# Last expert layer: row lists made for two experts and four tiles at a time, and row fetches that start by pairs of experts

### What does this kernel compute?

```python
def _L3_ffn_ref(x, Wg, W1, W2, W3):
    ...
    n = b * t
    capacity = max(1, int(CAPACITY_FACTOR * n / e))
    x_flat = x.reshape(n, c)
    scores = (x_flat @ Wg.T).T
    top_vals, token_idx = jax.lax.top_k(scores, capacity)
    token_w = jax.nn.softmax(top_vals, axis=-1)
    xg = x_flat[token_idx]
    h = jax.nn.silu(jnp.einsum('eic,ehc->eih', xg, W1)) * jnp.einsum('eic,ehc->eih', xg, W3)
    y = jnp.einsum('eih,ech->eic', h, W2) * token_w[..., None]
    out = jnp.zeros_like(x_flat).at[token_idx.reshape(-1)].add(y.reshape(-1, c))
    return out.reshape(b, t, c)
```

### Which lines change?

The 32 indicators are kept in number and size, but each now covers four tiles and two experts instead of one tile and eight experts (the table of numbers is repeated 2 times instead of 8, and the inner run of an operand is 2 elements instead of 8). They come in four groups, one for each pair of experts, of 8 indicators. Each group has its own 64 products, in PSUM banks 7 and 5 in turn, its own copy out, its own `place`, and its own three weighing steps. The first fetch waits for the first pair's `place` only. On TensorE the products of the fourth group come after the first expert's `w1` and `w3` products, and on VectorE the fourth group's copy and weighing come after the first expert's gating products. The sum of the softmax is asked for after the second group.

```diff
@@ -1808,7 +1808,7 @@
     f.back, f.rest, f.slot = r.many(3, 256)
     f.parts = [r.get(128).bitcast(BF16) for _ in range(3)]
     f.lo, f.hi = (r.get(128).bitcast(BF16) for _ in range(2))
-    f.nlo, f.nhi, f.ntile = r.get(512).bitcast(BF16), r.get(16).bitcast(BF16), r.get(512).bitcast(BF16)
+    f.nlo, f.nhi, f.ntile = r.get(128).bitcast(BF16), r.get(16).bitcast(BF16), r.get(512).bitcast(BF16)
     f.own = r.get(1)
     f.is_hi, f.planes = r.get(512).bitcast(BF16), r.get(5 * 512).bitcast(BF16)
     f.V = [f.planes[:, 1024 * v:1024 * v + 1024] for v in range(5)]
@@ -1829,7 +1829,7 @@
     f.s = sems(k, "f", logits=1, gexp=1, gated=16, lifted=16, silu=16, hidden=16, down=8)
     f.s |= again(k, "soft", by_pool=("gather", 2), by_dve=("sel", 4), by_pe=("mT", 3), stored=("mb", 1))
     f.s |= sems(k, "p", asked=COUNTS + 3, answered=COUNTS + 3, shifted=1, numbers=1, numbered=1, turned=16, taken=16, split=1,
-                spread=1, one=NT, found=NT, place=1, ys=8)
+                spread=1, one=NT, found=NT, place=4, ys=8)
     nth = lambda n, i: Sig(f.s[n].sem, f.s[n].base + i)
     f.s |= {"spread_out": nth("by_pool", 0), "built": nth("by_pool", 1)}
     f.s |= {"placed": nth("by_dve", 0), "peaked": nth("by_dve", 1), "top": nth("by_dve", 2), "edged": nth("by_dve", 3)}
@@ -1912,17 +1912,25 @@
     e.wait_ge(*s["numbered"](1))
     e.wait_ge(*s["spread"](1))
     planes = f.planes.rearrange("p (v t h e) -> p v t h e", v=5, h=4, e=8)
-    for i in range(NT):
-        one = f.is_lo[i % 8].rearrange("p (n e) -> p n e", e=8)
-        e.wait_ge(*s["one"](i + 1))
-        for x in range(8):
-            done(e.matmul(k.bank[7][:, 20 * x:20 * x + 20], one[:, :, x], planes[:, :, i, :, x],
-                          start=(i == 0 and x == 0), stop=(i == NT - 1 and x == 7)), s["found"], x == 7)
-        if i == 8:
-            e.wait_ge(*s["asked"](COUNTS + 3))
-            e.matmul(k.bank[6][:, 0:8], k.C["ones"], f.c8, start=True, stop=True).then_inc(s["answered"].sem, 1)
-    e.wait_ge(*s["place"](1))
+
+    def lists(g):
+        past(e, s["place"], g - 1)
+        for m in range(8):
+            one = f.is_lo[m].rearrange("p (t n e) -> p t n e", t=4, e=2)
+            e.wait_ge(*s["one"](8 * g + m + 1))
+            for t in range(4):
+                for x in range(2):
+                    done(e.matmul(k.bank[(7, 5)[g % 2]][:, 20 * x:20 * x + 20], one[:, t, :, x],
+                                  planes[:, :, 4 * m + t, :, 2 * g + x], start=(m + t + x == 0),
+                                  stop=(m == 7 and t == 3 and x == 1)), s["found"], t == 3 and x == 1)
+
+    lists(0)
+    lists(1)
+    e.wait_ge(*s["asked"](COUNTS + 3))
+    e.matmul(k.bank[6][:, 0:8], k.C["ones"], f.c8, start=True, stop=True).then_inc(s["answered"].sem, 1)
+    lists(2)
     for x in range(8):
+        e.wait_ge(*s["place"](min(x + 2, 4)))
         e.wait_ge(f.d_in[x % 3], 64 * (x // 3 + 1))
         past(e, s["taken"], x + 7)
         for j in range(4):
@@ -1936,6 +1944,8 @@
             past(e, s["hidden"], u - 1)
             e.matmul(k.bank[2 * (u % 2) + 1][:, :], w["w3"][:, 128 * u:128 * u + 128], f.xT[x % 2], start=True,
                      stop=True).then_inc(s["lifted"].sem, 1)
+        if x == 0:
+            lists(3)
         e.wait_ge(*s["hidden"](2 * x + 2))
         past(e, s["ys"], x - 1)
         for j in range(4):
@@ -1965,7 +1975,7 @@
     e.activation(f.E0, f.E0, ACT.Exp, bias=0.0, scale=1.0).then_inc(s["gexp"].sem, 1)
     number = k.bank[7][:, 0:128]
     e.wait_ge(*s["numbers"](1))
-    e.activation(f.nlo.rearrange("p (n e) -> p n e", e=8), bc(number, 8), ACT.Copy, bias=0.0, scale=1.0)
+    e.activation(f.nlo.rearrange("p (n e) -> p n e", e=2), bc(number, 2), ACT.Copy, bias=0.0, scale=1.0)
     e.activation(f.nhi.rearrange("p (n e) -> p n e", e=8), bc(number[:, 0:4], 8), ACT.Copy, bias=0.0, scale=1.0)
     e.activation(f.ntile.rearrange("p (n e) -> p n e", e=32), bc(number[:, 0:32], 32), ACT.Copy, bias=0.0, scale=128.0)
     e.activation(f.own, k.bank[7][:, 128:129], ACT.Copy, bias=0.0, scale=1.0).then_inc(s["numbered"].sem, 1)
@@ -2084,36 +2094,62 @@
             m.then_inc(s["spread"].sem, 1)
         else:
             c_.then(m)
-    for i in range(NT):
-        past(q, s["found"], i - 7)
-        q.tensor_tensor(v3(f.is_lo[i % 8], 8), v3(f.nlo, 8),
-                        f.lo[:, 8 * i:8 * i + 8].unsqueeze(1).broadcast_to([P, 128, 8]),
-                        ALU.is_equal).then_inc(s["one"].sem, 1)
-        if i == 3:
-            c_.then(q.tensor_tensor(A, E0, B, ALU.mult))
-            c_.hold(q)
-            q.tensor_reduce(c8, e_t(A), AX, ALU.add).then_inc(s["asked"].sem, 1)
-        if i == 20:
-            q.wait_ge(*s["answered"](COUNTS + 3))
-            c_.then(q.reciprocal(need, k.bank[6][:, 0:8]))
-    q.wait_ge(*s["found"](NT))
-    c_.then(q.tensor_copy(f.sums, k.bank[7][:, 0:160]))
-    c_.hold(q)
+    lo = f.lo.rearrange("p (m t e) -> p m t e", t=4, e=8)
     v4 = f.sums.rearrange("p (e v h) -> p e v h", v=5, h=4)
     x4 = lambda ap: ap.rearrange("p (e h) -> p e h", h=4)
-    q.tensor_tensor(x4(f.idx.bitcast(I32)), v4[:, :, 0], v4[:, :, 1], ALU.add).then_inc(s["place"].sem, 1)
-    c_.then(q.tensor_tensor(x4(f.wt), v4[:, :, 2], v4[:, :, 3], ALU.add))
+
+    def ones(g, ms):
+        for m in ms:
+            past(q, s["found"], 8 * (g - 1) + m + 1)
+            q.tensor_tensor(f.is_lo[m].rearrange("p (t n e) -> p t n e", t=4, e=2),
+                            f.nlo.rearrange("p (n e) -> p n e", e=2).unsqueeze(1).broadcast_to([P, 4, 128, 2]),
+                            lo[:, m, :, 2 * g:2 * g + 2].unsqueeze(2).broadcast_to([P, 4, 128, 2]),
+                            ALU.is_equal).then_inc(s["one"].sem, 1)
+
+    def place(g):
+        pair = slice(2 * g, 2 * g + 2)
+        q.wait_ge(*s["found"](8 * g + 8))
+        c_.then(q.tensor_copy(f.sums[:, 40 * g:40 * g + 40], k.bank[(7, 5)[g % 2]][:, 0:40]))
+        c_.hold(q)
+        q.tensor_tensor(x4(f.idx.bitcast(I32))[:, pair], v4[:, pair, 0], v4[:, pair, 1], ALU.add).then_inc(s["place"].sem, 1)
+
+    def weigh(g):
+        pair = slice(2 * g, 2 * g + 2)
+        wt = x4(f.wt)[:, pair]
+        c_.then(q.tensor_tensor(wt, v4[:, pair, 2], v4[:, pair, 3], ALU.add))
+        c_.hold(q)
+        c_.then(q.tensor_tensor(wt, wt, v4[:, pair, 4], ALU.add))
+        c_.hold(q)
+        c_.then(q.tensor_tensor(wt, wt, bc(need[:, pair], 4), ALU.mult))
+        c_.hold(q)
+
+    ones(0, range(8))
+    ones(1, range(2))
+    place(0)
+    ones(1, range(2, 8))
+    c_.then(q.tensor_tensor(A, E0, B, ALU.mult))
     c_.hold(q)
-    c_.then(q.tensor_tensor(x4(f.wt), x4(f.wt), v4[:, :, 4], ALU.add))
-    c_.hold(q)
-    c_.then(q.tensor_tensor(x4(f.wt), x4(f.wt), bc(need, 4), ALU.mult))
-    c_.hold(q)
+    q.tensor_reduce(c8, e_t(A), AX, ALU.add).then_inc(s["asked"].sem, 1)
+    ones(2, range(2))
+    q.wait_ge(*s["answered"](COUNTS + 3))
+    c_.then(q.reciprocal(need, k.bank[6][:, 0:8]))
+    place(1)
+    ones(2, range(2, 8))
+    weigh(0)
+    ones(3, range(2))
+    place(2)
+    ones(3, range(2, 8))
+    weigh(1)
+    weigh(2)
     for x in range(8):
         for u in (2 * x, 2 * x + 1):
             q.wait_ge(*s["silu"](u + 1))
             q.wait_ge(*s["lifted"](u + 1))
             past(q, s["down"], x - 1)
             q.tensor_tensor(f.h[u % 4], k.bank[2 * (u % 2) + 1][:, :], f.sil[u % 3], ALU.mult).then_inc(s["hidden"].sem, 1)
+        if x == 0:
+            place(3)
+            weigh(3)
         q.wait_ge(*s["down"](x + 1))
         if x >= 2:
             q.wait_ge(f.d_add, 64 * (x - 1))
@@ -2173,12 +2209,12 @@
     idx = f.idx.bitcast(U32)
 
     def fetch(n):
+        e.wait_ge(*s["place"](n // 2 + 1))
         past(e, s["ys"], n - 2)
         for j in range(4):
             e.indirect_dma_start(f.xg[n % 3][:, 256 * j:256 * j + 256], None, f.hrow[:, :],
                                  bass.IndirectOffsetOnAxis(ap=idx[:, 4 * n + j:4 * n + j + 1], axis=0)).then_inc(f.d_in[n % 3], 16)
 
-    e.wait_ge(*s["place"](1))
     e.wait_ge(f.d_row, 48)
     for x in range(3):
         fetch(x)
```

### Where does the old version spend its time?

The page is one execution under the profiler, slowest core; times in us unless marked ns, Lnnn a source line. Parts: engine busy times, 40 slices in busy tenths (PEclk is TensorE's granted clock), DMA queues, the critical chain, the costliest instruction groups (busy, mean ns, idle before and its releaser), DMA issues.

```text
span 3850.2 us, 93867 instructions
## 1 busy us (share of the span) xinstructions
PE 3530.7 (92%) x32902; PEld 2469.6 (64%) x32902; DVE 3045.3 (79%) x11258; ACT 2231.3 (58%) x6991; POOL 1445.6 (38%) x1750
## 2 busy tenths in 40 slices
PE   7999999999999989899989969989878999899865
PEld 6888888888888866666644433335555666555543
DVE  7888888888888866677779967767886777788761
ACT  5888888889888842267654434433333222377621
POOL 2554555555555510145448845520000000222117
PEclk9999999999999989989989989999988999799967
DMA  3000000000000012210000000000000000000023
GB/s 131 3 3 3 3 3 3 3 2 3 3 3 3 3 57 86 67 67 2 2 1 1 0 11 0 1 1 1 1 1 34 1 1 1 24 11 2 22 62 50
DMA packets 30899, 64.60 MB, mean 17 GB/s; under 512 B 3424, under 2 KB 19808, under 8 KB 29152
## 3 DMA queue, kind: packets, MB, share of 16 engines
q1 hardware_dynamic: 24288, 52.29, 3.9%
q0 software_dynamic: 6144, 6.30, 1.0%
HBM read 49.93 MB, written 8.65 MB: 15 GB/s over the span
## 4 chain that ended last, share of the span: by engine, by line
PE 70%; DVE 17%; ACT 5%; issue 5%; POOL 2%; DMA 1%; DVEq 0%; POOLq 0%; ACTq 0%; SPq 0%
PE ps L176 9%; PE ps L536 8%; PE ps L496 7%; PE ps L473 6%; PE ps L520 6%; PE ps L1679 3%; PE ps L1650 3%; PE ps L1648 3%; PE ps L2318 3%; PE ps L2305 2%; DVE gbbc L2357 2%; PE ps L1019 2%; DVE gbbc L2346 2%; DVE gbbc L2352 2%; PE ps L983 2%
## 5 line engine op out<-in xcount | busy, mean ns | idle before, releaser
L741 ACT ACTIVATE T<-T 128x128 f32<-128x128 f32 x1024 | 396.8, 397 | 8.9 <-DVE T L662 8.9
L741 ACT ACTIVATE W<-T 128x128 f32<-128x128 f32 x1024 | 397.2, 399 | 1.3 <-DVE T L662 1.3
L642 DVE CUSTOM_DVE_ANT_0 T<-ps,C 128x128 f32<-128x128 f32 x1536 | 381.7, 286 | 0.0
L652 DVE COPY_PREDICATED W<-gbbc,ps 128x512 f32<-128x512 int32 x512 | 342.8, 722 | 3.1 <-PE ps L176 2.6
L536 PE MATMUL ps<-W,gbbc 64*64 64x128 f32 (+1 forms) x6912 | 316.4, 311 | 2.1 <-DVE W L652 1.2
L496 PE MATMUL ps<-T 64*64 64x192 f32 (+2 forms) x8192 | 313.3, 290 | 4.2 <-DVE T L642 4.1
L176 PE MATMUL ps<-C,T 128*128 128x128 f32 (+1 forms) x1620 | 261.7, 298 | 49.9 <-DVE T L307 19.0
L1246 POOL TENSOR_TENSOR QK<-T,QK 128x512 fp32r<-128x512 f32 x128 | 161.9, 1274 | 380.4 <-ACT T L1206 264.0
L496 PEld LDWEIGHTS ps<-T 64*64 64x64 f32 x8192 | 254.4, 133 | 78.0 <-issue 45.5
L536 PEld LDWEIGHTS ps<-W,gbbc 64*64 64x64 f32 x6912 | 280.4, 133 | 24.8 <-PE ps L536 19.3
L832 POOL TENSOR_TENSOR W<-W,T 128x512 f32<-128x512 f32 x256 | 260.8, 1040 | 78.2 <-DVE T L669 78.2
(11 more groups left out here) (427 smaller groups left out, 8787.0 us busy)
## 6 DMA issues: line engine op xcount, KB each, us to landing
T<-crow_dram SPq DMA_DIRECT2D x128, 128.0 KB, 3.0
W<-in_l1f_dram SPq DMA_DIRECT2D x1, 6152.0 KB, 18.0
W<-in_l0a_dram SPq DMA_DIRECT2D x1, 5172.5 KB, 25.4
W<-in_l2f_dram SPq DMA_DIRECT2D x1, 3160.0 KB, 10.3
W<-in_l3f_dram SPq DMA_DIRECT2D x1, 3076.0 KB, 10.7
W<-in_sm_dram SPq DMA_DIRECT2D x1, 2729.0 KB, 9.0
W<-in_l0f_dram SPq DMA_DIRECT2D x1, 2256.0 KB, 30.2
X<-in_x_dram SPq DMA_DIRECT2D x1, 2048.0 KB, 7.7
```

Of the source, the lines that this page charges most:

```text
L642: done(e.tensor_tensor_reduce(sm[:, at:at + 128], src, m, 1.0, -3.0e38, ALU.add, ALU.max, mx[:, col:col + 1]), s["masked"], x == (3 if ban ...
L652: e.copy_predicated(a.PT[t % 2][:, 512 + 512 * j:1024 + 512 * j].rearrange("p (h w) -> p h w", h=4), is_.unsqueeze(1).broadcast_to([P, 4, ...
L741: done(e.activation(a.Pr[i % 4][:, at:at + w_], a.Sm[i % 2][:, at:at + w_], ACT.Exp, bias=a.ngs[i % 4][:, c:c + 1], scale=a.scale, accum_o ...
```

### How fast was the old version?

| what | us |
| --- | --- |
| median of 3 executions | 3859.81 (3853.47 to 3871.5) |
| profiled execution, its own time | 3851.95 |
| span of the profile | 3850.2 |
| 32 indicators on VectorE (L2089), from the first to the last | 3713.66 to 3734.07 |
| first row fetch on GpSimd (L2178) | 3735.68 |
| first add to the output on GpSimd (L2191) | 3754.75 |

### What was expected?

VectorE's list making, then GpSimd's nearly full queue, set the end; only the first add's lead counts. Outputs 5 us earlier, perhaps 7, taken as 6 off the median of 3859.8, gave 3854 us, range 3845 to 3864 us.

### What happened to the run time?

The edit hardly moved the run time (-0.29%).

| | kernel before | changed kernel |
| --- | --- | --- |
| median of 12 executions | 3857.59 us (3850.46 to 3871.5) | 3844.43 us (3836.91 to 3856.91) |
| ratio, 95% interval | | 0.9971 (0.9957 to 0.9985) |
| span of the profile | 3850.2 us | 3855.2 us |

The changed kernel is faster by 0.29% by the ratio, which on 3857.59 us is 11.2 us (5.8 to 16.6 us). The profiled execution of it, though, has a span 5 us longer than that of before. It enters the changed block 15.12 us later (first indicator at 3728.78 instead of 3713.66). Of the change only ScalarE's copy of the number table lies ahead of that point, 0.38 us instead of 1.02, and the first indicator comes 45.3 us behind the start of ScalarE's exponential before that copy in the changed kernel, 45.4 us in the kernel before. Each kernel has one profiled execution.

A forecast was written before the change was run, and what follows sets the result against it.

The forecast's parts named there:

- The later stretch keeps the gain: From the first add on, GpSimd's queue is nearly full, about 12.6 us an expert; not shortened, all later adds move along.
- The pace of the indicator: In VectorE's list making, an indicator takes about 0.61 us, the 32 of them about 20 us.
- The rival: On VectorE, indicators with two-element inner runs take 1.2 us; lists cost about 20 us more, kernel ends at 3867 us.
- The first pair's indices: In the list making, they come after about 10 indicators, near 3720.5, so first rows arrive long before TensorE is free.
- The end of the third group: Its list products end near 3732, after 24 indicators of 0.61 us plus 3.5; the first expert begins there, not at 3742.55.
- The fourth group inside the first expert: On TensorE, its 64 products sit inside the first expert's 10.2 us, at 0.083 us each 5.3 us.
- The sum: First expert's outputs ready for scaling near 3747.5 instead of 3752.8, 5 us earlier; 6 us taken off the median.
- hope for a quicker TensorE: In the first expert, the gain is perhaps 7 us instead of 5 if TensorE is quicker for having idled less.

### Why was the prediction right in direction and too small in size?

**The main cause.** The kernel became faster because the row fetches of the first two experts now run while the other lists are still being made. Before, TensorE sat idle for 7.75 us between the last list product and the first expert's transposes, since the first fetch was issued 22.0 us after the first indicator. Now it is issued after 7.3 us, and the transposes find their rows there. With the lists grouped but the fetch held to the end, the first add to the output came 43.86 us after the first indicator; with the fetch released early it came at 34.52 us. So the early fetch is worth 9.34 us. Putting the fourth group of products inside the first expert is worth 3.58 us more (to 30.94 us), and the grouping alone costs 2.77 us (43.86 against 41.09 us). The three add up to the measured 10.15 us, as steps from one kernel to the next must. The other way round, holding only the fetch back in the changed kernel gave 8.91 us back.

Each of these differences comes from one profile of each kernel and holds about 1 us of clock. The first expert's up products (its `w1` and `w3` products) start at a granted clock of 0.50, the lower level of 1.2 GHz, and end at 1.00, 2.4 GHz; when the clock rises differs. With the same work between its transposes and the first add the first expert took 12.20, 13.26 and 12.02 us at 0.78, 0.71 and 0.79, and with the fourth group inside it 14.35 and 13.31 us at 0.76 and 0.82. By the start of the transposes alone the early fetch is worth 8.10 us where the fourth group comes first (30.60 to 22.50 us), and 9.95 us in the changed order (26.54 to 16.59 us).

**The later stretch keeps the gain: right.** The prediction said that GpSimd's queue is nearly full from the first add on and is not shortened. The stretch from the first to the last add is 88.36 us in both kernels, and 88.1 to 88.3 us in three experiments that start it at other times. Each add occupies GpSimd for 1.58 us, each fetch for about 0.97 us, with 0.3 us around each.

**The pace of the indicator: right.** The prediction kept 0.61 us for an indicator whose inner run is two elements instead of eight. The trace has ten in 6.10 us. The rival, that an indicator with such short runs takes 1.2 us and the kernel slows to 3867 us, didn't come. The Trainium skill, VectorE: DVE Perf Modes, section "What auto-detection actually checks", says that the two-per-cycle mode of a two-input operation asks for 16-bit tensors with a step of one. By that rule both shapes keep the mode, and the trace agrees: 0.61 us for 1024 numbers a partition in both.

**The first pair's indices: right.** They were put 6.8 us after the first indicator; their sum began after 6.2 us and was there after 6.4, long before TensorE could use the rows.

**The end of the third group: too late by 1.7 us.** The prediction had 24 indicators plus 3.5 us of small steps, 18.3 us in all. The transposes started at 16.6 us. The last of the 24 indicators ends 16.2 us after the first began, so the steps between them are about 1.6 us, and the transposes start 0.4 us after it, behind the group's last products. The allowance of 3.5 us was too large.

**The fourth group inside the first expert: the step that failed.** The prediction priced its 64 products at 0.083 us each and added all 5.3 us to the first expert. Both parts were wrong. They took 2.56 us, 0.040 each, and a part of them filled a wait. The price was read from a row of the kernel before, 12 products in 1.00 us among the indicators. Two things are in that row. TensorE waited there for VectorE's next indicator after every eighth product: 184 products took 13.64 us, 0.074 each, eight to an indicator of 0.60 us, but when they had fallen behind the indicators for a moment they started 0.061 us apart (25 starts in 1.46 us). And the row has the old layout of the indicator. In the new layout they start about 0.04 us apart, and the clock isn't the reason. Here are the last eight products of the fourth group at a granted clock of 0.50, in the kernel that has this group ahead of the first expert, and the 64 of the changed kernel, with the stretch around them, at a granted clock of 1.00:

```profile
3729.65 0.48 PE L1923 MATMUL ps<-T,W 128*128 128x20 bf16 x8 [0.17 <-DVE W L2103]
```

```profile
3753.19 2.56 PE L1923 MATMUL ps<-T,W 128*128 128x20 bf16 x64
3753.19:3755.79 2.60, 2.60 (x67) 2.60 (x66) 0.69 (x1) 0.00 (x0) 0.00 (x0) 1.00 0.15 46
```

Products overlap, and one lasts 0.21 us in both. That leaves 0.27 us for seven steps from start to start at the low clock, 0.039 each, and 2.35 us for 63 steps at the high one, 0.037 each. What the layout has to do with it is said further on.

The first expert grew by 2.15 us from its transposes to the first add (12.20 to 14.35 us). The last two up products, the down products and the wait between them show where, before and after:

```profile
3747.90 1.07 PE L1934 MATMUL ps<-W 128*128 128x512 f32 x2
3748.80 1.02 PE L1937 MATMUL ps<-W 128*128 128x512 f32 x2
3750.68 2.05 PE L1944 MATMUL ps<-W 128*128 128x128 f32 x16 [0.85 <-DVE W L2116]
```

```profile
3750.72 1.77 PE L1942 MATMUL ps<-W 128*128 128x512 f32 x2
3752.33 1.02 PE L1945 MATMUL ps<-W 128*128 128x512 f32 x2
3753.46 0.69 DVE L2149 TENSOR_TENSOR W<-ps,T 128x512 f32<-128x512 f32 x1 [0.68 <-PE ps L1945]
3755.58 2.03 PE L1954 MATMUL ps<-W 128*128 128x128 f32 x16
```

Before, TensorE stood 0.85 us ahead of the down products, waiting for VectorE's second gating product. The fourth group's products now run in that gap, and the distance from the end of the up products to the first down product went from 0.86 to 2.23 us: 1.37 us is what the 64 products cost the path. Another 0.70 us is the clock: the third of the four up products took 1.77 us instead of 1.07. VectorE came to the first gating product about 1 us late, at 6.7 instead of 5.7 us after the transposes, since it was still weighing the pairs, but that cost nothing: the second gating product waited 0.68 us for TensorE, and the down products follow the fourth group's without a wait.

**The sum.** Predicted: transposes 10.5 us earlier less 5.3 us, so 5 us, taken as 6 with a hope for a quicker TensorE. Measured: 12.30 less 2.15 us, 10.15 us in the block. Both misses, 1.7 us on the lists' end and 3.2 us on the fourth group, went the same way. The hope was not borne out: over the first expert the granted clock was 0.76, and 0.78 before. For the whole kernel the ratio gives 11.2 us (5.8 to 16.6). The forecast of a gain within 0.5% held, though 6 us is little more than half of the measured one, and the median, 3844.43 us, lies 0.6 us below the range of 3845 to 3864 us. Part of it is the starting point: the repeats of the kernel before have a median of 3857.59 us, 2.2 us under the 3859.81 that the forecast started from. With the ratio on 3859.81 us it would be 3848.6 us.

### What carries over to other kernels?

When a long list of indices is made before indirect fetches start, reorder the making so that the first consumer's indices are complete first: here one quarter of the work released the fetch 15 us sooner, and 8 to 10 us of it reached the first add. A row of products that wait for their producer gives the producer's pace, not their price: divide a run without waits, in the layout that they will have. And where work moves into another stage, look for the idle time there that it fills: here 2.56 us of products made the stretch 1.37 us longer. For a change of 0.3%, count from the first instruction that it touches; two whole spans can point the wrong way.

### What did the runs show of the hardware?

**The time ahead of the block varies with the granted clock.** The first indicator came between 3707.46 us and 3736.55 us in the five profiles, a spread of 29 us in code that is the same but for the short copy on ScalarE. One stretch ahead of it carries a part of that, a layer far from the change, between the issues of two weight loads. Before, after, and with the fetches held back:

```profile
1682.77:2250.51 567.74, 529.69 (x3520) 281.70 (x3520) 477.05 (x1275) 320.59 (x576) 358.99 (x173) 0.98 0.03 12
```

```profile
1692.69:2268.62 575.93, 537.38 (x3524) 286.50 (x3523) 478.30 (x1280) 321.07 (x576) 359.00 (x172) 0.96 0.03 12
```

```profile
1686.01:2270.88 584.87, 547.90 (x3524) 292.45 (x3523) 478.75 (x1280) 320.98 (x576) 358.77 (x172) 0.94 0.03 12
```

TensorE's granted clock is 0.98, 0.96 and 0.94 of full speed, and the stretch takes 567.7, 575.9 and 584.9 us. The changed kernel's profile loses 8.2 us here; it had entered the stretch 9.9 us late, and it made up 3 us behind it, which gives the 15.1 us. The lead of 10.15 us in the block doesn't make up for them, so a faster kernel showed a longer span. The profile with the grouping alone has 567.8 us in this stretch, at 0.98, and still comes to the block 8.4 us later than the kernel before, so other stretches vary as well. Why the clock differs from one execution to the next stays open.

**The weight load and the pace of the products changed with the layout of the stationary operand.** The indicator is the operand that TensorE loads as weights. Before, an expert's column steps by eight 16-bit numbers, 16 bytes; with two experts it steps by two, 4 bytes. The list products' loads and products in the kernel before, and in the one with the grouping alone, both at a granted clock of 0.50 (busy us, mean ns | idle):

```profile
L1919 PE MATMUL ps<-T,W 128*128 128x20 bf16 x256 | 19.1, 219 | 8.7 <-DVE W L2089 8.7
L1919 PEld LDWEIGHTS ps<-T,W 128*128 128x128 bf16 x256 | 18.4, 165 | 9.9 <-issue 8.3 <-DVE W L2089 1.0
```

```profile
L1923 PE MATMUL ps<-T,W 128*128 128x20 bf16 x256 | 15.1, 205 | 13.3 <-DVE W L2103 10.1
L1923 PEld LDWEIGHTS ps<-T,W 128*128 128x128 bf16 x256 | 11.3, 114 | 17.4 <-issue 9.4 <-DVE W L2103 8.0
```

A load went from 165 to 114 ns on average, and 256 of them from 18.4 to 11.3 us of busy time. The products, free of waits, start 0.061 us apart in the old layout and 0.039 in the new one, at the same clock. The Trainium skill, SBUF — State Buffer, section "Door 1: The DMA port swizzle (why `[64,N]` ≈ `[32,N]`)", says that SBUF has 16-byte lines and that an access that crosses to a new one pays. A step of 16 bytes crosses with every column, and the trace agrees in direction. The same paragraph counts 8 bf16 numbers, which is this step, as a stride for free, and the 165 against 114 ns speak against that. But no run here changed the step alone: the new layout also has two experts' sums in turn where the old one had eight.

**Some fetches are slower beside VectorE's indicators.** The first five fetches of the changed kernel occupy GpSimd for 1.41, 1.26, 0.95, 1.21 and 1.28 us; in the kernel before, with VectorE idle, they take 1.21, 0.96, 0.95, 0.95 and 0.95 us. With the fetches held back the first two take 1.40 and 1.26 us while VectorE still makes indicators, and the rest 0.95 us or less. Not every one is slower: the sixth fetch of the changed kernel took 0.95 us beside indicators. The Trainium skill, SBUF — State Buffer, section "SBUF: two separate sides", says that GpSimd and a VectorE operation with two SBUF inputs take one port pair in turns. That would fit; no run here isolates it. It cost nothing on the path, as the rows were early.
